# A multi-stage graph and expert kernel: the four experts' outputs made during the edge sort and weighed after the gates are known

## The chip, the core and the metric

The kernel runs on one core of one Trainium2 chip. The metric is the device time of one execution in microseconds. The engines are TensorE (PE; its weight loads are listed apart as PEld), VectorE (DVE), ScalarE (ACT), GpSimd (POOL) and SyncE (SP, which here only issues DMAs).

## What is computed

The input is x of 128 x 128 x 128 (128 blocks of 128 rows of 128 numbers), with an adjacency for each block. Four layers follow one another, each added to its input: dense graph attention with a Gelu; a mixture of four experts whose gates come from a graph attention over 524,288 edges between all 16,384 rows; a grouped graph convolution; and a mixture of sixteen experts of which two are chosen. The change touches the second layer, cut here to what matters:

```python
x = x + _L0_ffn_ref(_layernorm(x), ...)          # inside it, x is the normalised input, M rows of 128
h = (x_flat @ W_gat).reshape(M, HEADS, NUM_EXPERTS)
src, dst = edges and self loops
e = leaky_relu(a_src[src] + a_dst[dst]); alpha = softmax of e over the edges of one dst
agg = segment_sum(h[src] * alpha, dst) + b_gat
scores = _layernorm(agg, ln_gamma, ln_beta).reshape(M, HEADS, NUM_EXPERTS).mean(1)
topk_s, topk_i = top_k(scores, 2); w = softmax(topk_s)
for ei in range(NUM_EXPERTS):                    # 4 experts, hidden width 256
    g = where(topk_i == ei, w, 0.0).sum(-1)
    hh = gelu(x @ W1[ei] + b1[ei])
    out = out + g[..., None] * (hh @ W2[ei] + b2[ei])
```

The experts' products need only x; the gates g need the whole way over the edges.

## The kernel before, in words

`build` calls one function per stage. Each stage is a block with a program for every engine; engines wait for one another by semaphores, and between stages all engines meet at a barrier. The order within an engine is the order of the code. K.X holds x (128 partitions, 128 blocks of 128 numbers), K.Y a second array of that size.

- `gelu_and_projection_stage` goes over the 128 blocks four at a time (U = 4, 32 turns). In a turn DVE normalises four blocks into `gp_y`, PE turns them into `gp_ps_T`, ACT copies them to `gp_yT` (L398), PE projects them (L390), and DVE takes the result a turn later (L439). ACT also takes the square root (L401) and the Gelu (L405) of other blocks in the same turn. X is written to DRAM (`rows_between`) on the way.
- `table_stage` splits the projected rows into parts. From here to `combine_stage` X is not read: it is loaded from DRAM again there.
- `sort_stage` sorts the 524,288 edge keys, 4096 in each of 128 partitions. DVE does all exchanges (L585, L586, L593, L594). The first part sorts inside the partitions. Then come seven rounds of two crossings each: PE turns the keys by 32 transposes per crossing (L653), ACT copies them back to the keys (L663), DVE does the exchanges. Behind the second crossing of a round stand twelve exchange steps over whole rows. SP loads the edges at the start and stores the sorted keys at the end. POOL has nothing to do.
- Then the stages over the sorted edges (`find_stage`, `rows_stage`, `sums_stage`) and `combine_stage`, which ends in the scores `K.gates4`; `top2_stage` makes the gates of them and loads the four experts' weights.
- `experts_stage` (tiles `x_`; in the changed kernel the tiles `x_W` are the same weights): for each four blocks, DVE normalises the rows, PE turns rows and gates, and for each of four experts PE makes the first products (`x_ps_h`, L1615, 512 columns), ACT the Gelu with the bias (`x_hid`, L1677), PE the second products (`x_ps_o`, L1602), and DVE adds them to X with the gate as a factor (L1756). The bias of the second layer is a small product of the gates with `B2` (`x_ps_b`, L1610). SP loads the next stage's weights and adjacencies (`gc_`) meanwhile.

A product of 32-bit numbers counts twice in the trace's instructions, a transpose once.

## Time and profile before

| | |
|---|---|
| runs of the kernel | 6356.43 us median of 3 (6347.15 to 6368.24) |
| the profiled execution | 6364.19 us |
| its span, first to last instruction | 6362.3 us |
| busy: DVE, PE, ACT, POOL | 4460.7, 3051.1, 2119.1, 1904.3 us |
| mean granted TensorE clock | 0.640 of full speed |

Busy shares of the whole span say little here, as every stage has another engine that sets its pace; they are read stage by stage. The granted clock has two levels, 0.5 (1.2 GHz) and 1.0 (2.4 GHz); a value between them is a mean over a stretch.

### The profile page before, as it was taken

The numbers are of one execution on the slowest core, as the hardware profiler recorded it, in microseconds if no ns is written. First come the engines' busy times: TensorE is split into PE (matmuls) and PEld (weight loads), VectorE is DVE, ScalarE is ACT, GpSimd is POOL, SyncE is SP. The second block draws the span as 40 slices with busy tenths as digits, with TensorE's granted clock in tenths as the row PEclk, the third lists the DMA queues.
The fourth block names the chain that finished last, engine by engine and source line by source line (L and its number), as shares of the span: only waits on it lengthen the run. The fifth ranks groups of instructions, "written<-read, shape, count | busy, mean of one in ns | idle before, by whom it ended". The sixth has DMA issues, their size and how long they took to land. (4 is left out here: it accounts for less than half of the span.)

```text
span 6362.3 us, 100891 instructions
## 1 busy us (share of the span) xinstructions
PE 3051.1 (48%) x32420; PEld 2683.1 (42%) x32421; DVE 4460.7 (70%) x8502; ACT 2119.1 (33%) x3586; POOL 1904.3 (30%) x1654
## 2 busy tenths in 40 slices
PE   4633000111003333377777777771899784339700
PEld 3522000110003333376676777761666574238600
DVE  7677899889546777688888888877444455753366
ACT  4744000110000000166666666662444342114300
POOL 3022000000347200165555555550000003750176
PEclk8855555555555555566666565665999896569855
DMA  3000000000128889611111111122000001138722
GB/s 113 0 28 28 26 0 0 0 0 0 36 56 283 299 303 307 223 41 40 40 40 40 40 41 40 40 39 66 15 0 0 11 1 46 51 115 264 213 76 73
DMA packets 330643, 482.77 MB, mean 76 GB/s; under 512 B 51327, under 2 KB 254389, under 8 KB 309444
## 3 DMA queue, kind: packets, MB, share of 16 engines
q1 hardware_dynamic: 144724, 297.07, 14.0%
q0 software_dynamic: 62192, 110.85, 7.0%
q10 hardware_dynamic: 123648, 73.94, 3.8%
q8 instruction: 31, 0.51, 0.0%
q14 instruction: 48, 0.39, 0.0%
HBM read 362.86 MB, written 115.55 MB: 75 GB/s over the span
## 5 line engine op out<-in xcount | busy, mean ns | idle before, releaser
L1127 POOL DMA_INDIRECT su_got<-unit_rows,su_src x768 | 968.0, 1260 | 1233.7 <-ACTq L1188 557.6
L1142 PE MATMUL su_ps_t<-ident_b,su_hot 128*128 128x128 bf16 x6144 | 700.6, 298 | 427.2 <-DVE su_hot L1237 299.8
L1142 PEld LDWEIGHTS su_ps_t<-ident_b,su_hot 128*128 128x128 bf16 x6144 | 597.2, 161 | 504.0 <-issue 311.0
L1194 ACT ACTIVATE su_turned<-su_ps_t 128x1024 bf16<-128x1024 bf16 x768 | 740.8, 1016 | 59.1 <-PE su_ps_t L1142 59.1
L1004 PE MATMUL ro_ps<-parts,ro_hot 128*128 x5120 | 289.8, 234 | 448.3 <-DVE ro_hot L1031 448.3
L653 PE MATMUL so_ps<-const,so_keys 128*128 128x128 f32 x448 | 78.9, 359 | 883.1 <-DVEq L616 774.5
L1237 DVE TENSOR_TENSOR su_hot<-su_places,su_local 128x2048 bf16<-128x2048 bf16 x384 | 470.4, 1225 | 36.7
L1004 PEld LDWEIGHTS ro_ps<-parts,ro_hot 128*128 128x128 bf16 x5120 | 265.0, 127 | 473.4 <-issue 472.3
L653 PEld LDWEIGHTS so_ps<-const,so_keys 128*128 128x128 f32 x448 | 75.3, 193 | 886.6 <-DVEq L616 776.0
L744 POOL DMA_INDIRECT fi_probe<-sorted_keys,fi_chunk_idx x129 | 123.2, 955 | 1074.4 <-DVEq L829 1033.6
L1161 PE MATMUL su_ps_s<-su_parts,su_hot 128*128 128x60 bf16 x6144 | 416.5, 242 | 7.4 <-DVEq L1285 7.4
L1161 PEld LDWEIGHTS su_ps_s<-su_parts,su_hot 128*128 128x128 bf16 x6144 | 411.8, 167 | 7.6 <-DVEq L1285 7.6
L1037 DVE TENSOR_REDUCE ro_rows<-ro_ps 128x640 f32<-128x1920 f32 x160 | 344.5, 2154 | 96.8 <-DMA unit_rows<-ro_rows 96.7
L2546 POOL DMA_INDIRECT cl_got<-expert_results,place x256 | 254.9, 996 | 416.0 <-PEq L2502 338.3
L1756 DVE SCALAR_TENSOR_TENSOR X<-x_ps_o,x_g,X 128x128 f32 (+1 forms) x512 | 144.2, 345 | 318.7 <-PE x_ps_o L1602 314.1
L663 ACT ACTIVATE so_keys<-so_ps 128x512 f32<-128x512 f32 x112 | 62.1, 601 | 902.5 <-PE so_ps L653 902.2
L585 DVE TENSOR_TENSOR so_keys<-so_keys 128x2048 f32<-128x2048 f32 (+1 forms) x152 | 288.6, 1899 | 60.3 <-ACT so_keys L663 50.8
L1602 PEld LDWEIGHTS x_ps_o<-x_W,x_hid 128*128 128x128 f32 x2048 | 256.9, 199 | 121.2 <-ACT x_hid L1677 75.8
L1602 PE MATMUL x_ps_o<-x_W,x_hid 128*128 128x128 f32 x2048 | 264.4, 285 | 49.7 <-ACT x_hid L1677 49.7
L586 DVE TENSOR_TENSOR so_keys<-so_keys 128x2048 f32<-128x2048 f32 (+1 forms) x152 | 287.6, 1892 | 0.0
L2145 POOL DMA_INDIRECT expert_rows<-R,place x256 | 254.1, 992 | 103.2 <-issue 78.3
L1031 DVE TENSOR_SCALAR ro_hot<-ro_lows,const 128x4096 bf16<-128x4096 bf16 x160 | 206.4, 1290 | 110.1 <-DMA ro_lows<-src_low 109.7
(431 smaller groups left out, 7294.0 us busy)
## 6 DMA issues: line engine op xcount, KB each, us to landing
ro_lows<-src_low SPq DMA_DIRECT2D x160, 1024.0 KB
unit_rows<-ro_rows ACTq DMA_DIRECT2D x160, 336.0 KB
ce_w<-in_fpack SPq DMA_DIRECT2D x144, 321.0 KB, 4.1
ce_x<-expert_rows SPq DMA_DIRECT2D x144, 128.0 KB, 3.5
expert_results<-ce_out ACTq DMA_DIRECT2D x144, 128.0 KB, 3.7
su_got<-unit_rows,su_src POOLq DMA_INDIRECT x768
rows_between<-X SPq DMA_DIRECT2D x32, 256.0 KB, 2.0
out_x<-cl_z SPq DMA_DIRECT2D x32, 256.0 KB, 2.2
```

The costliest lines, as they stand in the source:

```text
L585: dve.tensor_tensor(o[:, :, 0, :], a[:, :, 0, :], a[:, :, 1, :], ALU.min)
L586: dve.tensor_tensor(o[:, :, 1, :], a[:, :, 0, :], a[:, :, 1, :], ALU.max)
L1004: ins = pe.matmul(ps[u][:, t * RUN + n, 0:3 * ROW], hot[u][:, t * RUN + n, :], K.parts[:, bass.ds(src[t], 1), :].rearrange("p a c -> p (a ...
L1037: dve.tensor_reduce(rows[u][:, :, :, 0:ROW].rearrange("e t k c -> e (t k) c"), ps[u][:, :, 0:3 * ROW].rearrange("e n (s c) -> e n c s", s= ...
L1127: pool.indirect_dma_start(got[u][:, t, :, :].rearrange("e k c -> e (k c)"), None, D["rows"], bass.IndirectOffsetOnAxis(ap=src[u][:, t:t + ...
L1142: ins = pe.transpose(ps_t[t % 2][:, r, :], hot[u][:, :, t * RUN + r], K.ident_b[:, :])
L1161: ins = pe.matmul(ps_s[u][:, t, 0:3 * ROW], hot[u][:, :, t * RUN + r], parts[u][:, t * RUN + r, :], start=r == 0, stop=r == RUN - 1)
L1194: act.activation(turned[:, t * RUN:(t + 1) * RUN, :], ps_t[t % 2][:, :, :], ACT.Copy).then_inc(t_used, 1)
L1237: dve.tensor_tensor(hot[u][:, :, part], places[:, :, part], local[:, part].unsqueeze(1).to_broadcast([P, P, N // 2]), ALU.is_equal).then_i ...
L1602: ins = pe.matmul(ps_o[e % 2][:, u, :], hid[e % 2][:, c, u * P:(u + 1) * P], W2[:, e % E, c, :], start=c == 0, stop=c == C2 - 1)
L2145: pool.indirect_dma_start(D["slots"], bass.IndirectOffsetOnAxis(ap=K.place[:, b, c:c + 1], axis=0), K.R[:, b, :], None).then_inc(sent, 16)
L2546: pool.indirect_dma_start(got[it % R][:, u, c, :], None, D["results"], bass.IndirectOffsetOnAxis(ap=K.place[:, U * it + u, c:c + 1], axis= ...
```

## The change

The four experts' outputs, without gates and without the second bias, are computed in `sort_stage` by PE and ACT and stored to DRAM (`outputs_of_four`); `experts_stage` gives way to `weigh_experts_stage`, which loads them again, weighs them with the gates, and adds them to X. For this the Gelu stage keeps the normalised rows, turned, in K.Y (one more ACT copy in a turn); the keys and the edge arrays of the sort lie in X's place; the turned keys have four PSUM banks instead of eight; the experts' weights are loaded in the sort, and the next stage's weights behind the last row load of the new stage. Of the 32 groups of four blocks, 18 are put ahead of the first crossing and two behind every second crossing. In the new stage DVE weighs experts 0 and 1 itself; ACT scales the outputs of experts 2 and 3, and PE adds these two and the bias product in PSUM, the first two by products with the identity.

```diff
             def turn(it, k):
                 if alive(it - 5):
                     act.wait_ge(yT_done, it - 4)
+                    act.activation(K.Y[:, bass.ds(U * (it - 5), U), :], ps_T[:, :, :], ACT.Copy)
                     act.activation(yT[:, :, :], ps_T[:, :, :], ACT.Copy).then_inc(yT_ready, 1)
                 if alive(it) or alive(it - 3):
                     act.wait_ge(stats_done, it + 1)
...
-def sort_stage(nc, K, D):
+def sort_stage(nc, K, D, V):
...
-        keys = [sb("keys0", [P, CH]), sb("keys1", [P, CH])]
-        s_in, d_in = sb("s_in", [P, CH], I32), sb("d_in", [P, CH], I32)
-        ps = ctx.enter_context(nc.psum_tensor("so_ps", [P, CH], F32))
...
+        places = K.X[:, :, :].rearrange("p b f -> p (b f)").rearrange("p (s c) -> p s c", c=CH)
+        keys = [places[:, 0, :], places[:, 1, :]]
+        s_in, d_in = places[:, 2, :].bitcast(I32), places[:, 3, :].bitcast(I32)
+        RING = 4
+        C2 = HID // P
+        UNITS = STEPS * GE
+        hid = [sb(f"hid{k}", [P, C2, U * P]) for k in range(2)]
+        result = [sb(f"result{k}", [P, U * F]) for k in range(RING)]
+        ps = ctx.enter_context(nc.psum_tensor("so_ps", [P, RING, 4 * P], F32))
+        ps_h = [ctx.enter_context(nc.psum_tensor(f"so_ps_h{c}", [P, U * P], F32)) for c in range(C2)]
+        ps_o = [ctx.enter_context(nc.psum_tensor(f"so_ps_o{k}", [P, U, F], F32)) for k in range(2)]
...
+        first = STEPS - 2 * (CROSS // 2)
+        spare = {0: range(0, first)}
+        for x in range(1, CROSS, 2):
+            spare[x + 1] = range(first + x - 1, first + x + 1)
...
             sp.dma_start(s_in[:, :], D["src_col"]).then_inc(loaded, 16)
             sp.dma_start(d_in[:, :], D["dst_col"]).then_inc(loaded, 16)
+            bring(sp, weights_in, V.loads)
+            for n in range(UNITS):
+                sp.wait_ge(o_taken, n + 1)
+                sp.dma_start(D["expert_out"][n // GE, :, n % GE, :], result[n % RING][:, :]).then_inc(kept[n % RING], 16)
+            for k in range(RING):
+                sp.wait_ge(kept[k], 16 * (UNITS // RING))
             sp.wait_ge(sorted_ready, 1)
             sp.dma_start(D["sorted"].rearrange("(p c) -> p c", p=P), keys[final][:, :]).then_inc(stored, 16)
             sp.wait_ge(stored, 16)
...
         @block.tensor
         def _(pe):
-            for x in range(CROSS):
-                for c in range(ROWS_A):
-                    if c % 16 == 0:
-                        pe.wait_ge(half_ready, 2 * x + c // 16 + 1)
-                    if c % 4 == 0 and x:
-                        pe.wait_ge(taken, 8 * (x - 1) + c // 4 + 1)
-                    ins = pe.transpose(ps[:, c * P:(c + 1) * P], keys[plan[x]][:, c * P:(c + 1) * P], K.ident)
-                    if c % 4 == 3:
-                        ins.then_inc(turned, 1)
+            def second(n):
+                pe.wait_ge(h_ready, C2 * (n + 1))
+                at_least(pe, o_taken, n - 1)
+                for u in range(U):
+                    for c in range(C2):
+                        ins = pe.matmul(ps_o[n % 2][:, u, :], hid[n % 2][:, c, u * P:(u + 1) * P],
+                                        V.W2[:, n % GE, c, :], start=c == 0, stop=c == C2 - 1)
+                ins.then_inc(o_done, 1)
+            def experts(b):
+                rows = K.Y[:, U * b:U * (b + 1), :].rearrange("p u n -> p (u n)")
+                for n in range(GE * b, GE * (b + 1)):
+                    for c in range(C2):
+                        at_least(pe, h_ready, C2 * (n - 1) + c + 1)
+                        pe.matmul(ps_h[c][:, :], V.W1[:, n % GE, c * P:(c + 1) * P], rows, start=True,
+                                  stop=True).then_inc(h_done, 1)
+                    if n:
+                        second(n - 1)
+            pe.wait_ge(weights_in, 16 * len(V.loads))
+            for x in range(CROSS + 1):
+                for b in spare.get(x, ()):
+                    experts(b)
+                if x == CROSS:
+                    break
+                for n in range(ROWS_A // 4):
+                    if n % 4 == 0:
+                        pe.wait_ge(half_ready, 2 * x + n // 4 + 1)
+                    at_least(pe, taken, 8 * x + n - RING + 1)
+                    for c in range(4):
+                        ins = pe.transpose(ps[:, n % RING, c * P:(c + 1) * P],
+                                           keys[plan[x]][:, (4 * n + c) * P:(4 * n + c + 1) * P], K.ident)
+                    ins.then_inc(turned, 1)
+            second(UNITS - 1)
         @block.scalar
         def _(act):
-            for x in range(CROSS):
+            def take(n):
+                act.wait_ge(o_done, n + 1)
+                at_least(act, kept[n % RING], 16 * (n // RING))
+                act.activation(result[n % RING][:, :], ps_o[n % 2][:, :, :].rearrange("p u f -> p (u f)"),
+                               ACT.Copy).then_inc(o_taken, 1)
+            def experts(b):
+                for n in range(GE * b, GE * (b + 1)):
+                    for c in range(C2):
+                        act.wait_ge(h_done, C2 * n + c + 1)
+                        at_least(act, o_done, n - 1)
+                        act.activation(hid[n % 2][:, c, :], ps_h[c][:, :], ACT.Gelu,
+                                       bias=V.B1[:, n % GE, c:c + 1]).then_inc(h_ready, 1)
+                    if n:
+                        take(n - 1)
+            act.wait_ge(weights_in, 16 * len(V.loads))
+            for x in range(CROSS + 1):
+                for b in spare.get(x, ()):
+                    experts(b)
+                if x == CROSS:
+                    break
                 for n in range(8):
                     part = slice(n * 4 * P, (n + 1) * 4 * P)
                     act.wait_ge(turned, 8 * x + n + 1)
-                    act.activation(keys[1 - plan[x]][:, part], ps[:, part], ACT.Copy).then_inc(taken, 1)
+                    act.activation(keys[1 - plan[x]][:, part], ps[:, n % RING, :], ACT.Copy).then_inc(taken, 1)
+            take(UNITS - 1)
...
-def experts_stage(nc, K, D, tag, E, V, func, gates=None, router=None, affine=None, ahead=()):
...
+def weigh_experts_stage(nc, K, D, V, ahead):
...
+        rows = [sb(f"rows{k}", [P, GE, U, F]) for k in range(RING)]
+        scaled, gT = [sb(f"scaled{k}", [P, 2, U, F]) for k in range(2)], [sb(f"gT{k}", [GE, U, P]) for k in range(2)]
+        ps_g, ps_s = [pb(f"ps_g{k}", [P, U, P]) for k in range(2)], [pb(f"ps_s{k}", [P, U, F]) for k in range(2)]
...
         @block.sync
         def _(sp):
+            for b in range(STEPS):
+                at_least(sp, added, b - RING + 1)
+                at_least(sp, scaled_ready, b - RING + 1)
+                sp.dma_start(rows[b % RING][:, :, :, :].rearrange("p e u f -> p (e u f)"),
+                             D["expert_out"][b].rearrange("p e c -> p (e c)")).then_inc(rows_in[b % RING], 16)
+            bring(sp, ahead_in, ahead)
         @block.tensor
+            def turn_gates(b):
+                at_least(pe, gT_ready, b - 1)
                 for u in range(U):
+                    ins = pe.transpose(ps_g[b % 2][0:GE, u, :], K.gates4[:, U * b + u, :], K.ident)
+                ins.then_inc(gT_done, 1)
+            turn_gates(0)
+            for b in range(STEPS):
+                if b + 1 < STEPS:
+                    turn_gates(b + 1)
+                pe.wait_ge(scaled_ready, b + 1)
+                pe.wait_ge(gT_ready, b + 1)
+                at_least(pe, added, b - 1)
+                pe.matmul(ps_s[b % 2][:, :, :], K.ident, scaled[b % 2][:, 0, :, :], start=True, stop=False)
                 for u in range(U):
+                    pe.matmul(ps_s[b % 2][:, u, :], gT[b % 2][:, u, :], V.B2[:, :], start=False, stop=False)
+                ins = pe.matmul(ps_s[b % 2][:, :, :], K.ident, scaled[b % 2][:, 1, :, :], start=False, stop=True)
+                ins.then_inc(summed, 1)
         @block.scalar
         def _(act):
+            def copy_gates(b):
+                act.wait_ge(gT_done, b + 1)
+                at_least(act, summed, b - 1)
+                act.activation(gT[b % 2][:, :, :], ps_g[b % 2][0:GE, :, :], ACT.Copy).then_inc(gT_ready, 1)
+            copy_gates(0)
+            for b in range(STEPS):
+                if b + 1 < STEPS:
+                    copy_gates(b + 1)
+                act.wait_ge(rows_in[b % RING], 16 * (b // RING + 1))
+                at_least(act, summed, b - 1)
+                for e in range(2):
+                    for u in range(U):
+                        ins = act.activation(scaled[b % 2][:, e, u, :], rows[b % RING][:, 2 + e, u, :], ACT.Copy,
+                                             scale=K.gates4[:, U * b + u, 2 + e:3 + e])
+                ins.then_inc(scaled_ready, 1)
         @block.vector
         def _(dve):
+            def add(b):
+                dve.wait_ge(summed, b + 1)
+                X = K.X[:, U * b:U * (b + 1), :]
+                dve.tensor_tensor(X, X, ps_s[b % 2][:, :, :], ALU.add).then_inc(added, 1)
+            for b in range(STEPS):
+                dve.wait_ge(rows_in[b % RING], 16 * (b // RING + 1))
+                for e in range(2):
                     for u in range(U):
+                        X = K.X[:, U * b + u, :]
+                        dve.scalar_tensor_tensor(out=X, in0=rows[b % RING][:, e, u, :],
+                                                 scalar=K.gates4[:, U * b + u, e:e + 1], in1=X, op0=ALU.mult,
+                                                 op1=ALU.add)
+                    dve.drain()
+                if b:
+                    add(b - 1)
+            add(STEPS - 1)
+            dve.drain()
...
+        D["expert_out"] = nc.dram_tensor("outputs_of_four", [STEPS, P, GE, U * F], F32, kind="Internal").ap()
...
-                K.parts = rows.enter_context(nc.sbuf_tensor("parts", [P, B, 3 * ROW], BF16))
-                with nc.sbuf_tensor("zeros", [P, TQ * P], F32) as K.zeros:
-                    with nc.sbuf_tensor("Y", [P, B, F], F32) as K.Y:
+                rb = lambda n, s, d=F32: rows.enter_context(nc.sbuf_tensor(n, s, d))
+                K.parts = rb("parts", [P, B, 3 * ROW], BF16)
+                K.tail = rb("chunk_tail", [P, ROWS_A])
+                with nc.sbuf_tensor("Y", [P, B, F], F32) as K.Y:
+                    with nc.sbuf_tensor("zeros", [P, TQ * P], F32) as K.zeros:
                         dense_attention_stage(nc, K, D)
                         gat_weights_stage(nc, K, D)
                         gelu_and_projection_stage(nc, K, D)
                     table_stage(nc, K, D)
-                rb = lambda n, s, d=F32: rows.enter_context(nc.sbuf_tensor(n, s, d))
-                K.tail, K.dst_turned = rb("chunk_tail", [P, ROWS_A]), rb("dst_turned", [P, NQ * P, RUN])
+                    with ExitStack() as held:
+                        X4 = expert_weights(nc, held, "x4_", GE, D["W1"], D["b1"], D["W2"])
+                        sort_stage(nc, K, D, X4)
+                K.dst_turned = rb("dst_turned", [P, NQ * P, RUN])
                 K.unit_at, K.unit_step = rb("unit_at", [P, B], I32), rb("unit_step", [P, B])
-                sort_stage(nc, K, D)
...
         with ExitStack() as held:
-            X4 = expert_weights(nc, held, "x4_", GE, D["W1"], D["b1"], D["W2"], D["b2"])
-            top2_stage(nc, K, K.gates4, GE, "t4_", X4.loads)
+            V4 = Buffers()
+            V4.B2 = held.enter_context(nc.sbuf_tensor("B2", [GE, F], F32))
+            top2_stage(nc, K, K.gates4, GE, "t4_", [(V4.B2[:, :], D["b2"])])
             CV = gcn_weights(nc, held, D)
-            experts_stage(nc, K, D, "x4_", GE, X4, ACT.Gelu, gates=K.gates4, ahead=CV.loads)
+            weigh_experts_stage(nc, K, D, V4, CV.loads)
             grouped_gcn_stage(nc, K, D, CV)
```

Lines of the changed kernel stand under other numbers than before. On PE, in the sort, the only rows before are the transposes of all fourteen crossings (`so_ps<-const,so_keys`), between the entry and the exit of the stage:

```order
L383 COMPARE_AND_BRANCH
L327 UNCONDITIONAL_BRANCH
L645 UNCONDITIONAL_BRANCH
L653 MATMUL so_ps<-const,so_keys 128x128 x448
L529 UNCONDITIONAL_BRANCH
```

Now, at the first round (`so_ps_h` is the first product from the rows in Y, `so_ps_o` the second one, `so_ps<-const,X` the transposes of two crossings, from the keys in X):

```order
L688 MATMUL so_ps_h<-Y,x_W 128x512 x2
L679 MATMUL so_ps_o<-x_W,so_hid 128x128 x8
L704 MATMUL so_ps<-const,X 128x128 x64
L688 MATMUL so_ps_h<-Y,x_W 128x512 x2
L679 MATMUL so_ps_o<-x_W,so_hid 128x128 x8
```

All of a stretch's units stand ahead of the next round's transposes on PE, so these would wait for a late unit. On ACT, in the loop of the Gelu stage, a turn before (`gp_yT` the copy that PE's projection needs, `gp_std` the roots, `gp_post` the Gelu):

```order
L398 ACTIVATE gp_yT<-gp_ps_T 128x512
L400 REGISTER_ALU
L401 ACT_TABLE_LOAD
L401 ACTIVATE gp_std<-gp_mv,eps 128x8
L404 REGISTER_ALU
L405 ACT_TABLE_LOAD
L405 ACTIVATE gp_post<-gp_pre 128x512
```

and now:

```order
L399 ISA
L399 ACTIVATE Y<-gp_ps_T 128x512
L400 ACTIVATE gp_yT<-gp_ps_T 128x512
L402 REGISTER_ALU
L403 ACT_TABLE_LOAD
L403 ACTIVATE gp_std<-gp_mv,eps 128x8
L406 REGISTER_ALU
L407 ACT_TABLE_LOAD
L407 ACTIVATE gp_post<-gp_pre 128x512
```

The copy to Y stands ahead of the one that was there. On PE, in the stage behind the gates, a step of four blocks before (from the transposes of the next rows on):

```order
L1579 MATMUL x_ps_T<-const,x_y 128x128 x4
L1592 MATMUL x_ps_b<-const,x_g 4x128 x4
L1615 MATMUL x_ps_h<-x_yT,x_W 128x512 x2
L1598 REGISTER_ALU
L1602 MATMUL x_ps_o<-x_W,x_hid 128x128 x8
L1610 MATMUL x_ps_b<-x_B,x_gT 128x128 x4
```

and now, one turn (`we_ps_g` the turned gates of the next turn, `we_ps_s` the sum of the two scaled outputs and the bias):

```order
L1592 MATMUL we_ps_g<-const,gates 4x128 x4
L1602 MATMUL we_ps_s<-we_scaled,const 128x512
L1604 MATMUL we_ps_s<-B,we_gT 128x128 x4
L1605 MATMUL we_ps_s<-we_scaled,const 128x512
L1592 MATMUL we_ps_g<-const,gates 4x128 x4
```

The turning of the gates of turn b+1 stands ahead of the sum of turn b and behind that of turn b-1.

## Rows read from the trace of the kernel before

**Rows 1.** Stretches: length, busy us of each engine, granted clock, DMA share, GB/s.

```profile
652.30:1068.50 416.20, 0.00 (x0) 0.00 (x0) 397.53 (x300) 0.00 (x0) 0.00 (x0) 0.50 0.02 10
...
4456.30:5060.90 604.60, 549.06 (x3072) 400.88 (x3072) 247.68 (x960) 285.14 (x416) 6.23 (x32) 0.96 0.02 4
```

**Rows 2.** Timeline, experts, PE at the high clock: start us, us, instruction.

```profile
5038.20 0.60 PE L1592 MATMUL x_ps_b<-const,x_g 128*4 128x128 f32 x4
...
5042.23 1.15 PE L1610 MATMUL x_ps_b<-x_B,x_gT 4*128 4x128 f32 x8
...
5046.92 1.88 PE L1615 MATMUL x_ps_h<-x_yT,x_W 128*128 128x512 f32 x4
...
5048.64 1.95 PE L1602 MATMUL x_ps_o<-x_W,x_hid 128*128 128x128 f32 x16
...
5050.42 1.88 PE L1615 MATMUL x_ps_h<-x_yT,x_W 128*128 128x512 f32 x4
```

**Rows 3.** Timeline, PE, the experts' first products, at the low clock.

```profile
4460.80 1.06 PE L1592 MATMUL x_ps_b<-const,x_g 128*4 128x128 f32 x4
...
4462.62 2.04 PE L1610 MATMUL x_ps_b<-x_B,x_gT 4*128 4x128 f32 x8 [0.77 <-ACT x_gT L1655]
```

**Rows 4.** Timeline, PE in the sort: first and third crossing, idle before.

```profile
1068.54 5.27 PE L653 MATMUL so_ps<-const,so_keys 128*128 128x128 f32 x32 [432.38 <-DVEq L616]
...
1136.64 5.34 PE L653 MATMUL so_ps<-const,so_keys 128*128 128x128 f32 x32 [57.02 <-DVEq L616]
```

**Rows 5.** Timeline, DVE in a crossing beside PE and ACT, and behind it.

```profile
1379.36 1.23 DVE L585 TENSOR_TENSOR so_keys<-so_keys 128x1024 f32<-128x1024 f32 x1 [3.02 <-ACT so_keys L663]
...
1381.64 1.22 DVE L585 TENSOR_TENSOR so_keys<-so_keys 128x1024 f32<-128x1024 f32 x1
```

**Rows 6.** DMA issues by line: KB each, us from issue to landing.

```profile
so_d_in<-in_dst_col SPq DMA_DIRECT2D x1, 2048.0 KB, 11.8
...
const<-in_consts SPq DMA_DIRECT2D x1, 1050.5 KB, 5.0
...
rows_between<-X SPq DMA_DIRECT2D x32, 256.0 KB, 2.0
```

**Rows 7.** Timeline, Gelu stage: two turns, idle time and releaser in brackets.

```profile
485.13 0.24 DVE L439 COPY TA<-gp_ps_o 128x80 f32 x1 [0.32 <-issue]
...
491.27 0.60 ACT L398 ACTIVATE gp_yT<-gp_ps_T 128x512 f32<-128x512 f32 x1 [4.16 <-PE gp_ps_T L386]
...
491.92 1.90 PE L390 MATMUL gp_ps_o<-wgat,gp_yT 128*128 128x24 f32 x8 [0.69 <-ACT gp_yT L398]
...
493.98 0.24 DVE L439 COPY TA<-gp_ps_o 128x80 f32 x1 [0.39 <-PE gp_ps_o L390]
```

**Rows 8.** Groups by line: count, busy us, mean ns of one, idle before.

```profile
L1677 ACT ACTIVATE x_hid<-x_ps_h,x_B 128x512 f32<-128x512 f32 x256 | 158.5, 685 | 158.2 <-PE x_ps_h L1615 157.8
...
L1199 ACT ACTIVATE su_msg<-su_both 128x128 f32<-128x128 f32 x192 | 59.1, 308 | 3.2 <-DVE su_both L1259 3.2
...
L1756 DVE SCALAR_TENSOR_TENSOR X<-x_ps_o,x_g,X 128x128 f32 (+1 forms) x512 | 144.2, 345 | 318.7 <-PE x_ps_o L1602 314.1 <-issue 2.9
...
L1743 DVE TENSOR_TENSOR X<-X,x_ps_b 128x512 f32 (+1 forms) x32 | 22.0, 688 | 17.3 <-issue 10.6 <-PE x_ps_b L1610 4.9
```

**Rows 9.** Timeline, PE in the attention stage, behind two pauses.

```profile
97.55 2.07 PE L203 MATMUL ga_ps_out<-ga_Wh,ga_probT 128*128 128x128 f32 x8 [4.09 <-DVE ga_probT L292]
...
106.68 1.16 PE L203 MATMUL ga_ps_out<-ga_Wh,ga_probT 128*128 128x128 f32 x8 [2.13 <-DVE ga_probT L292]
```

**Rows 10.** Stretches of 2 us there, columns as in the first group.

```profile
96.00:98.00 2.00, 0.46 (x2) 0.46 (x3) 1.43 (x4) 1.99 (x6) 0.00 (x0) 0.50 0.00 0
...
102.00:104.00 2.00, 2.00 (x18) 2.00 (x18) 1.53 (x9) 1.17 (x2) 0.00 (x0) 0.90 0.00 0
...
106.00:108.00 2.00, 1.32 (x9) 1.19 (x10) 0.83 (x4) 1.87 (x4) 0.00 (x0) 1.00 0.00 0
```

**Rows 11.** Timeline, SP's queue in the experts' stage: its last loads.

```profile
4472.89 6.83 SPq L88 DMA_DIRECT2D gc_adjt<-in_adjT  x10
```

More of the change, by code:

```diff
@@ L1472, in _, with expert_weights @@
             dve.drain()
-def expert_weights(nc, ctx, tag, E, w1, b1, w2, b2):
+def expert_weights(nc, ctx, tag, E, w1, b1, w2):
     sb = lambda n, s: ctx.enter_context(nc.sbuf_tensor(tag + n, s, F32))
@@ L1627, in _ @@
-            at_least(pe, w_in, 16 * loads)
-            transpose_rows(0, 0)
-            if router:
-                score(0, 0)
-            transpose_gates(0, 0)
-            step(0, 0, former=False)
-            with pe.Fori(0, STEPS // 2 - 1) as i:
-                step(2 * i + 1, 1)
-                step(2 * i + 2, 0)
-            step(last, 1, more=False)
-            second(last, E - 1)
+                    ins = pe.transpose(ps_g[b % 2][0:GE, u, :], K.gates4[:, U * b + u, :], K.ident)
```

252 lines of the change are left out of this document (13 added, 239 removed).

## The prediction

> **What bounds the kernel now.** I read first the table of stretches, to see what each stage pays for. Stages end in a barrier of all engines, so a microsecond taken from a stage's own last chain is a microsecond of the span, and nothing leaks from one stage into the next. Two stretches matter [rows 1]. From 652.3 to 1068.5 us the sort builds its keys and sorts inside the partitions: VectorE (DVE) is busy 397.5 of 416.2 us and TensorE (PE) does nothing at all. From 4456.3 to 5060.9 us the four experts run: PE is busy 549 of 604.6 us at a granted clock of 0.96, DVE only 248. So one stage is bound by DVE with PE empty, the other by PE. The timeline of the experts shows the price of one unit (one expert, four blocks of rows): the first product at 5046.92, the next unit's at 5050.42, so 3.50 us, of which 1.72 us is the wide product and 1.78 us the second one, back to back [rows 2]. Then PE alone in the sort: 432.38 us empty before the first crossing, and 57.02 us before the third [rows 4]; the third is the first of seven such stretches (twelve exchange steps each, the last one after the last crossing).
>
> **The removed stage.** All of 4456.3 to 5060.9 us goes: 604.6 us [rows 1].
>
> **Experts under the sort.** PE does 128 units in the order "wide products of unit n, second products of n-1". At 3.50 us that is 72 units = 252 us in the first stretch and 8 units = 28 us in each later one. The weights come behind the keys on SP's queue. The second key array lands 11.8 us after its issue [rows 6], just behind the stretch's start, so at about 664.5 us; 1 MB more, at the 5.0 us of the constants' load [rows 6], is there by 670 at the latest. 670 + 252 + some 3 us for a start at the low clock = 925, and the first crossing begins at 1068.5 [rows 4]: 143 us to spare. Each later stretch needs 28 + 3 = 31 us of 57 [rows 4]. ScalarE (ACT) does two Gelus and one copy per unit: at most 2 x 0.685 + 0.60 = 1.97 us [rows 7, 8], below 3.50, and the crossings' copies stand before each stretch's units in its program. Nothing of this ends last, if DVE is not slowed. The crossing shows DVE beside both other engines: an exchange of 128x1024 takes 1.23 us while PE and ACT work on the keys, and 1.22 us after [rows 5]. Cost taken: 0. The four banks left for the turned keys cost nothing either, while PE's four transposes are no faster than ACT's copy of 0.60 us; should PE run into ACT, ACT was already what ended that crossing. If the cover is gone, the price is the rival "late crossing". The 128 stores have the shape of the spill of X, 256 KB in 2.0 us [rows 6], one per 3.5 us, with four units' time (14 us) before a buffer is wanted again: 0. Behind a store SP holds only the next store and, at the end, the sorted keys, which come 55 us after the last stretch began.
>
> **The copy in the Gelu stage.** ACT makes a second 0.60 us copy, ahead of the one that PE's projection waits for. In every other turn DVE already waits for that projection: ACT copies at 491.27, PE projects 491.92 to 493.82, DVE takes the result at 493.98 after 0.39 us of waiting [rows 7]. There all of it is paid. In the turns between, DVE takes it at 485.13 after 0.32 us that no projection caused [rows 7], so most of the 0.6 is slack; I take 0.1. 16 x (0.62 + 0.1) = 12 us; bounds 0 (the turns re-phase) and 32 x 0.62 = 20.
>
> **The new stage.** Its four sides per turn of four blocks:
> - The load is 1 MB; 5.0 us for the constants' 1050 KB [rows 6], and four buffers ahead. Hidden, but the first: it was nowhere issued earlier, so about 6 us at the start.
> - DVE: 8 x 0.345 + 0.69 = 3.4 us at most [rows 8].
> - ACT: a copy of the gates (512 wide, 0.6) and 8 scalings of 128x128. A single activation of that size takes 308 ns [rows 8]; in a row they overlap somewhat (158.5 us for 256 Gelus is 0.62 each, for 0.685 alone) [rows 8]. I take 2.0 us for the eight, bounds 1.9 and 8 x 0.308 = 2.5. Sum 2.6.
> - PE: 4 gate transposes 0.60; the wide sums with the identity are two products of the shape of the first layer, 1.72 together; 8 short ones for the bias 1.08 (1.15 less the tail) [rows 2]. Sum 3.4 us at the high clock. At the low one 1.06 for the transposes and 2.04 for the bias [rows 3], and 3.4 for the wide ones: 6.5.
>
> These do not overlap as the doubled buffers suggest. ACT's copy of the gates for turn b+1 waits for the sum of turn b-1, and stands ahead of the scalings of turn b, on which PE's sum of turn b waits. So every turn is a ring: PE sums, PE turns the next gates, ACT copies, ACT scales, PE sums. The period is PE plus ACT plus three hand-overs of about 0.06 us (ACT's copy ends at 491.87, PE begins at 491.92 [rows 7]): 3.4 + 2.6 + 0.2 = 6.2 us at the high clock, 6.5 + 2.8 = 9.3 at the low one. PE stands still for 2.8 us in each turn, and the clock decides. The attention stage has such pauses: after 4.09 us of waiting, PE begins at 97.55 with 8 products in 2.07 us; after 2.13 us the same 8 take 1.16 [rows 9]. The granted clock reads 0.50 at 96 to 98 us, 0.90 at 102 to 104, and still 1.00 after the shorter pause [rows 10]. So 4.09 us cost the clock, 2.13 did not, and it came back some 4.8 us into the work (a mean of 0.90 from 102 to 104 is a rise at 102.4). A pause of 2.8 us, repeated and as long as nearly half of the turn, I put on the losing side: 4.8 us at the low clock do 2.4 of the 3.4 us, 1.0 remains at the high one, so PE takes 5.8 and the turn 8.5 us. 32 x 8.5 = 272, with the start of 6 and a last addition of 1: 279 us.
>
> The Trainium skill, "TensorE: Matmul & The Clock Gate", section "HAM oscillation — how this bites in real kernels", says that a loop of matmuls that waits for its operands in each turn can be throttled again in each wait and begin each turn cold. By it the turn would be the one just taken; a reading of the 2.13 us pause as typical would give 6.2 us a turn and 205 us for the stage. This trace shows both sides and leaves it open.
>
> The weights of the next stage were loaded at the start of the old one, and its last list of loads was issued by 4472.89 + 6.83 = 4479.7 [rows 11], 23.4 us after the stage began. Now they stand on SP behind the last row load, which waits for turn 27's addition, four turns (34 us) from the end. 23.4 and a few for landing fit; at 6.2 us a turn (25 us) some 3 us would stick out.
>
> **Sum.** The profiled execution took 6364.2 us (span 6362.3). 6364.2 - 604.6 + 279 + 12 = 6050.6. The median of the runs shown lies 7.8 lower, so 6042 is predicted. 0.3% of this kernel (19 us) is about what a measurement can tell from no change.
>
> **Rivals.**
> - The clock stays high in the new stage: 6.2 us a turn, 198 + 7 us. For it: the pause of 2.13 us that cost nothing. Against it: 2.8 is longer and comes every turn. 6356.4 - 604.6 + 205 + 12 = 5969.
> - The clock is low in all of it: 9.3 us a turn, or 9.8 with scalings of 2.5; 298 to 314 and 7. Time 6069 to 6085. For it: the turns' rhythm may never give the clock back before the work is over. Against it: it came back within 4.8 us, and PE has 6.5 us to do.
> - Late crossing, that is, the change does only a part of what it says: PE runs at the low clock under the sort, 7.0 us a unit. 72 x 7.0 = 504 us from 670 is 1174, 106 us late; the later stretches (56 of 57 us) just fit. 6042 + 106 = 6148. Against it: the same products ran back to back at 0.96 in the old stage [rows 1], with nothing else asked of ACT than here.
> - Slower than before: the ring of four result buffers throttles the units to the pace of the stores. With u us a unit the lateness is 72u - 398 in the first stretch and 7 x (8u - 57) in the others, 128u - 797; it eats the gain of 314 from u = 8.7 on, which wants stores that land 35 us after issue. The 2.0 us of the same shape [rows 6] speaks against it; at u = 10 the kernel would take 6042 + 483 = 6525.
>
> **Chances and range.** The forecast 0.58 (6005 to 6075 by its own bounds: turns of 7.6 to 9.3 us); high clock 0.15; low clock 0.18; late crossing 0.05; slower 0.03; a gain eaten to within 0.3% 0.01. The range takes in the first three with the bounds of the copy's cost (0 to 20) and of the scalings: 5960 to 6110. It leaves out some 0.09 at the late crossing and beyond, and the tails of the two clock cases, some 0.08. Faster by more than 0.3%: 0.96.
>
> **What would show it.** In the profile of the changed kernel: the first wide product of the sort at about 670 us and PE empty again from about 925 to the first crossing, which still starts near 1080 (12 us later for the Gelu stage); every later stretch with PE busy for its first 31 us; DVE's exchanges unchanged; the stage with `we_` tiles 270 to 290 us long, with PE's waits on ACT's scalings and ACT's on PE's sums both in every turn, DVE waiting for both, and a granted clock between 0.5 and 1. The prediction is wrong if the clock in that stage is at one level throughout, if the scalings cost other than 0.2 to 0.31 us, if a crossing waits for PE's units, or if the exchanges slow beside the new traffic (1% is 4 us in the first stretch alone, where DVE is busy 397.5 us [rows 1]).

## The result: 6090.8 us, and where the forecast was short

The changed kernel takes 6090.76 us (median; 6084.25 to 6092.8), the kernel before took 6359.91 beside it. The ratio is 0.9577, with an interval of 0.9558 to 0.9595: faster, as forecast, but 49 us above the forecast of 6042, and inside the range. The profiled execution took 6092.8 us with a span of 6090.8; the span of before was 6362.3, so 271.5 us were won. Where a kernel below was run once, one time is given; repeated runs of one kernel lay up to 21 us apart (before: 6347.15 to 6368.24).

The stretches come first, with the columns of [rows 1]: the sort up to its first crossing, and the new stage.

```profile
662.20:1079.60 417.40, 252.40 (x1424) 182.08 (x1424) 397.73 (x300) 142.68 (x216) 0.00 (x0) 0.80 0.16 58
4473.70:4787.90 314.20, 217.28 (x512) 103.62 (x512) 92.31 (x288) 93.61 (x288) 0.00 (x0) 0.53 0.34 114
```

In the sort PE now works 252.4 us where it did nothing, and DVE's busy time is what it was (397.73 us for 397.53). The stage that took 604.6 us is replaced by one of 314.2 us, and there the granted clock is 0.53. That is the result in two lines: the work under the sort cost next to nothing (0.8 us, see the sum below), and the new stage ran at the low clock for nearly all of its time.

PE in the sort of the changed kernel, on the timeline (second products of two units that follow each other, then the first and the third crossing):

```profile
684.50 1.95 PE L679 MATMUL so_ps_o<-x_W,so_hid 128*128 128x128 f32 x16
...
688.01 1.95 PE L679 MATMUL so_ps_o<-x_W,so_hid 128*128 128x128 f32 x16
...
1079.64 5.89 PE L704 MATMUL so_ps<-const,X 128*128 128x128 f32 x32 [147.95 <-DVEq L643]
...
1147.88 5.90 PE L704 MATMUL so_ps<-const,X 128*128 128x128 f32 x32 [28.98 <-DVEq L643]
```

A unit takes 3.51 us from one second product to the next. Ahead of the crossings PE is still idle, and what it waits for is DVE, as in [rows 4]: 147.95 us are left of 432.38, and 28.98 of 57.02. No crossing waits for the experts. The costliest exchange of DVE (152 instructions) has a mean of 1899 ns in both kernels.

One turn of the Gelu stage. ACT's new copy stands at 484.80, the one that PE needs at 485.29:

```profile
484.80 0.60 ACT L399 ACTIVATE Y<-gp_ps_T 128x512 f32 x1 [4.69 <-PE gp_ps_T L386]
...
485.29 0.59 ACT L400 ACTIVATE gp_yT<-gp_ps_T 128x512 f32<-128x512 f32 x1
...
485.93 1.91 PE L390 MATMUL gp_ps_o<-wgat,gp_yT 128*128 128x24 f32 x8 [1.29 <-ACT gp_yT L400]
...
488.01 0.24 DVE L441 COPY TA<-gp_ps_o 128x80 f32 x1 [0.40 <-PE gp_ps_o L390]
```

DVE now waits for the projection in this turn too. The stage's end moves from 637.4 to 647.3 us, 9.9 us for a forecast of 12.

One turn of the new stage, PE and ACT on the timeline:

```profile
4639.35 2.07 PE L1602 MATMUL we_ps_s<-we_scaled,const 128*128 128x512 f32 x2 [3.01 <-ACT we_scaled L1623]
...
4641.35 2.07 PE L1604 MATMUL we_ps_s<-B,we_gT 4*128 4x128 f32 x8
...
4643.36 2.08 PE L1605 MATMUL we_ps_s<-we_scaled,const 128*128 128x512 f32 x2
...
4645.22 1.06 PE L1592 MATMUL we_ps_g<-const,gates 128*4 128x128 f32 x4
...
4646.32 0.59 ACT L1613 ACTIVATE we_gT<-we_ps_g 4x512 f32<-4x512 f32 x1 [7.02 <-PE we_ps_g L1592]
4646.81 2.43 ACT L1623 ACTIVATE we_scaled<-we_rows,gates 128x128 f32<-128x128 f32 x8
...
4649.30 2.08 PE L1602 MATMUL we_ps_s<-we_scaled,const 128*128 128x512 f32 x2 [3.01 <-ACT we_scaled L1623]
```

Read the brackets. PE waits 3.01 us for ACT's scalings, ACT waits 7.02 us for PE's turned gates: two engines that take turns. PE works from 4639.35 to 4646.28 (6.93 us), ACT to 4649.24 (2.96 us), and the next turn begins at 4649.30, 9.95 us after this one. The stretches of 2 us show the clock across the turn before, whose work PE begins at 4629.40:

```profile
4629.40 2.08 PE L1602 MATMUL we_ps_s<-we_scaled,const 128*128 128x512 f32 x2 [3.01 <-ACT we_scaled L1623]
...
4630.00:4632.00 2.00, 2.00 (x5) 0.59 (x3) 0.00 (x0) 0.00 (x0) 0.00 (x0) 0.50 0.23 94
...
4634.00:4636.00 2.00, 2.00 (x6) 0.52 (x4) 0.48 (x1) 0.00 (x0) 0.00 (x0) 0.50 0.00 0
```

After 6.6 us of work without a gap it still reads 0.50, the lower of the two levels (1.2 GHz). Of the 32 turns 28 begin at it. Ahead of the other four the clock came up only as PE's work of the turn before ended or later, and it was gone again within 2 us of work; the first wide product of one of them shows it:

```profile
4619.88 1.65 PE L1602 MATMUL we_ps_s<-we_scaled,const 128*128 128x512 f32 x2 [3.01 <-ACT we_scaled L1623]
```

That, and the high clock from some 4784 us to the stage's end, is why the mean is 0.53 and not 0.50.

The sum by stages: 604.6 us gone and 314.2 come, 9.9 in the Gelu stage, 0.8 more up to the end of the sort, 6.7 in the stages between the sort and the new stage, and 1.5 behind it: -604.6 + 314.2 + 9.9 + 0.8 + 6.7 + 1.5 = -271.5. The 0.8 us are lost at the start of the sort: DVE's first instruction begins 13.2 us after the stage's first load is issued, 12.3 in the kernel before. The 8.2 us (6.7 and 1.5) lie in stages whose code is the same. The new stage begins at 4463.1 us in one and at 4475.2 in another of the kernels below that don't differ up to there, so I read them as scatter.

### The profile page after: what moved, and what is told of

The parts are those of the page before. It is cut to its first block and busy times, and to the rows that moved or that the text cites. A ratio compares the mean times of both kernels' runs of the same rounds, so it can differ in the third digit from the quotient of the medians.

```text
span 6090.8 us, 99966 instructions
## 1 busy us (share of the span) xinstructions
PE 3154.1 (52%) x32420; PEld 2700.1 (44%) x32421; DVE 4303.6 (71%) x7830; ACT 2197.0 (36%) x3874; POOL 1908.5 (31%) x1622
## 5 line engine op out<-in xcount | busy, mean ns | idle before, releaser
L612 DVE TENSOR_TENSOR X<-X 128x2048 f32<-128x2048 f32 (+1 forms) x152 | 288.6, 1899 | 59.5 <-ACT X L736 50.0
L704 PE MATMUL so_ps<-const,X 128*128 128x128 f32 x448 | 80.0, 362 | 428.8 <-DVEq L643 322.2
L1089 ACT ACTIVATE ro_rows<-dst_turned 128x32 f32 (+1 forms) x160 | 43.3, 271 | 696.1 <-DMA unit_rows<-ro_rows 547.7
L613 DVE TENSOR_TENSOR X<-X 128x2048 f32<-128x2048 f32 (+1 forms) x152 | 287.4, 1891 | 0.0
L1283 ACT ACTIVATE su_parts<-su_msg 128x640 bf16<-128x640 f32 x192 | 142.3, 741 | 394.5 <-DVEq L1354 394.5
L679 PEld LDWEIGHTS so_ps_o<-x_W,so_hid 128*128 128x128 f32 x2048 | 248.6, 192 | 60.7 <-issue 60.7
L704 PEld LDWEIGHTS so_ps<-const,X 128*128 128x128 f32 x448 | 76.5, 195 | 432.0 <-DVEq L643 323.5
L688 PE MATMUL so_ps_h<-Y,x_W 128*128 128x512 f32 x512 | 242.5, 596 | 33.2 <-DMA x_W<-in_W 32.4
```

The source lines that it names most:

```text
L612: dve.tensor_tensor(o[:, :, 0, :], a[:, :, 0, :], a[:, :, 1, :], ALU.min)
L613: dve.tensor_tensor(o[:, :, 1, :], a[:, :, 0, :], a[:, :, 1, :], ALU.max)
L679: ins = pe.matmul(ps_o[n % 2][:, u, :], hid[n % 2][:, c, u * P:(u + 1) * P], V.W2[:, n % GE, c, :], start=c == 0, stop=c == C2 - 1)
```

## Experiments

**The order of ACT in the new stage.** The ring theory says that the turn is PE plus ACT only because the next gates' copy stands ahead of the scalings.

```
-                if b + 1 < STEPS:
-                    copy_gates(b + 1)
                 act.wait_ge(rows_in[b % RING], 16 * (b // RING + 1))
...
                 ins.then_inc(scaled_ready, 1)
+                if b + 1 < STEPS:
+                    copy_gates(b + 1)
```

> ACT's copy of the next gates stands behind the scalings instead of ahead of them; nothing else is changed. Ring theory (each turn of 9.94 us is PE's 6.9 us at the low clock plus ACT's 3.0 us, one after the other): ACT scales the next turn while PE sums this one, so the turn falls to PE's work alone. At the low clock 6.9 us, a stage of some 227 us and a time near 6004; if PE, now without pauses, also gets its high clock, 3.5 us, a stage of 118 to 130 us (the next stage's loads stick out by some 10) and a time near 5905. Rival, the loads of 1 MB a turn or VectorE set the turn: 9.9 us as before, 6091.

Measured: 5913.7 us (5910.97 to 5920.56), ratio to before 0.9298 (0.9282 to 0.9313), so 177 us below the changed kernel with nothing but the order of one copy changed, 9 above the 5905 expected with the high clock. The timeline of one turn, and of the end of the stage:

```profile
4541.25 1.02 PE L1602 MATMUL we_ps_s<-we_scaled,const 128*128 128x512 f32 x2
...
4541.94 2.43 ACT L1621 ACTIVATE we_scaled<-we_rows,gates 128x128 f32<-128x128 f32 x8
...
4544.68 1.02 PE L1602 MATMUL we_ps_s<-we_scaled,const 128*128 128x512 f32 x2
...
4595.84 0.69 DVE L1632 TENSOR_TENSOR X<-X,we_ps_s 128x512 f32<-128x512 f32 x1 [2.59 <-PE we_ps_s L1605]
4601.96 6.99 SPq L88 DMA_DIRECT2D gc_adjt<-in_adjT  x10
4610.87 1.00 SPq L1711 DMA_DIRECT2D gc_rows<-X  x1
```

and one of its stretches:

```profile
4500.00:4550.00 50.00, 50.00 (x236) 27.76 (x234) 42.08 (x133) 42.61 (x132) 0.00 (x0) 1.00 0.87 307
```

The turn is 3.43 us. PE is busy all of the time, at clock 1.00, and ACT scales beside it. The loads carry 307 GB/s where 114 were enough before, so they did not limit the changed kernel, nor did DVE. The stage takes 135.7 us, of which 14.3 lie between the last addition's end (4596.53) and the next stage (4610.87), while SP still issues that stage's loads: what hid these in the changed kernel was the slow turn.

**The clock alone.** To tell the clock from the order, PE's pause is filled and the order left as it is.

```
+        warm, ps_w, warm_ready = sb("warm", [P, U, F]), pb("ps_w", [P, U, F]), sem("warm_ready")
...
+                for _ in range(3):
+                    pe.matmul(ps_w[:, :, :], K.ident, warm[:, :, :], start=True, stop=True)
                 pe.wait_ge(scaled_ready, b + 1)
```

> Three more wide products of zeros, into a bank of their own that nobody reads, stand on PE after the turned gates, where it waits for ACT. Theory that the pause of 3.0 us in each turn keeps PE at the low clock: with the pauses filled the clock reads 1.0, the three products (2.6 us) lie beside ACT's copy and scalings, and the turn is 6.2 to 6.4 us although PE does more: a stage of 205 to 212 us, time near 5986. Rival, the clock is low for another reason: the products cost 2.0 us each in place of a pause of 3.0, the turn is 12.9 us, the stage 415 us, time near 6190.

Measured: 5995.2 us (5993.12 to 5996.61), ratio 0.9423 (0.9408 to 0.9439). PE does more and the kernel is 96 us faster (expected 5986, with turns of 6.2 to 6.4 us). The whole stage as one stretch, in this kernel:

```profile
4473.60:4694.80 221.20, 202.48 (x704) 95.46 (x704) 92.32 (x288) 93.61 (x288) 0.53 (x1) 0.99 0.48 163
```

At clock 0.99 it takes 221.2 us. The ring is still there: PE 3.7 us and ACT 2.9 us in a turn of 6.7. So the lower level cost 93 us of the 314.2.

**PE's part, ACT's part.** First the four products for the biases are left out, then four of ACT's eight scalings.

```
-                for u in range(U):
-                    pe.matmul(ps_s[b % 2][:, u, :], gT[b % 2][:, u, :], V.B2[:, :], start=False, stop=False)
```

> The four products that add the experts' second biases are left out (so the biases are missing from the output). Ring theory: PE's part of the turn falls by the 1.85 us that they take at the low clock, the turn from 9.94 to 8.1 us, the stage by 59 us, time near 6032. If ACT or the loads set the turn: 9.9 us and 6091.

```
-                ins = pe.matmul(ps_s[b % 2][:, :, :], K.ident, scaled[b % 2][:, 1, :, :], start=False, stop=True)
+                ins = pe.matmul(ps_s[b % 2][:, :, :], K.ident, rows[b % RING][:, 3, :, :], start=False, stop=True)
...
-                for e in range(2):
+                for e in range(1):
```

> ACT makes four scalings a turn instead of eight; the second wide product reads the fourth expert's rows as they were loaded (so that expert is not weighed by its gate). PE's work is the same. Ring theory at the low clock: the turn falls by 4 x 0.29 = 1.2 us to 8.8, the stage by 37 us, time near 6054; if the shorter pause (1.8 us for 3.0) lets the clock up, 5.0 us a turn, 165 us, time near 5942. If PE alone or the loads set the turn: 9.9 us and 6091.

Measured, one run each: 5994.63 without the biases (96 us less, more than the 59 of the theory at a constant clock), 6024.78 with four scalings (66 less, between its two figures). Both parts of the ring count, so neither the loads nor PE nor ACT alone set the turn. In the kernel with four scalings a turn at the low clock is 8.78 us, the forecast 8.8 (two starts of PE):

```profile
4591.65 2.08 PE L1602 MATMUL we_ps_s<-we_scaled,const 128*128 128x512 f32 x2 [1.84 <-ACT we_scaled L1623]
...
4600.43 2.08 PE L1602 MATMUL we_ps_s<-we_scaled,const 128*128 128x512 f32 x2 [1.84 <-ACT we_scaled L1623]
```

The surprise is the other kernel. One turn of it, without the biases, on PE:

```profile
4596.20 2.08 PE L1602 MATMUL we_ps_s<-we_scaled,const 128*128 128x512 f32 x2 [3.01 <-ACT we_scaled L1621]
...
4598.07 1.51 PE L1603 MATMUL we_ps_s<-we_scaled,const 128*128 128x512 f32 x2
...
4599.42 0.60 PE L1592 MATMUL we_ps_g<-const,gates 128*4 128x128 f32 x4
```

The pause is the same 3.01 us, and the first product starts at the low clock as before, but here the clock comes back: the second wide product takes 1.51 us for 2.08, and the gates 0.60 for 1.06. The mean clock is 0.74 over the stage, where PE does less work. With four scalings the pause is shorter, 1.84 us, and the clock is lower, 0.59. The length of the pause alone doesn't explain this.

**Products of four rows.** The biases' products differ from the others in one thing: they have 4 rows, not 128 (the 4x128 in their row). They are now made 128 high with rows of zeros, which adds nothing to the sums.

```
-        gT = [sb(f"gT{k}", [GE, U, P]) for k in range(2)]
+        gT = [sb(f"gT{k}", [P, U, P]) for k in range(2)]
+        tall, tall_ready = sb("tall", [P, F]), sem("tall_ready")
...
+            for t in (*gT, tall):
+                pool.memset(t[:, :] if t is tall else t[:, :, :], 0.0)
+            pool.drain()
+            pool.tensor_copy(tall[0:GE, :], V.B2[:, :]).then_inc(tall_ready, 1)
...
-                    pe.matmul(ps_s[b % 2][:, u, :], gT[b % 2][:, u, :], V.B2[:, :], start=False, stop=False)
+                    pe.matmul(ps_s[b % 2][:, u, :], gT[b % 2][:, u, :], tall[:, :], start=False, stop=False)
```

> The changed kernel with the four products for the biases made 128 rows high in place of 4: the rows behind the four experts' are zeros in both operands, the sums are the same, and ACT's order and its waits are as they were. Where the biases were left out, the clock came back within some 3.2 us of work behind the same pause of 3.0 us; in the changed kernel it does not in 6.9 us of work. Theory that the products of four rows between the wide ones are what keeps it away: it comes back as there, 3.2 us at the low clock and the rest of PE's work (3.4 us in all at the high one) in 1.8 us, the turn falls from 9.9 to some 8.2 us, the stage by 55 us, time near 6036. Rival, the pause in relation to the work is what matters, and the rows are not: 9.9 us a turn and 6091.

Measured: 6013.39 us in one run, 77 below the changed kernel, for 55 expected. PE in two turns:

```profile
4599.37 2.00 PE L1610 MATMUL we_ps_s<-we_scaled,const 128*128 128x512 f32 x2 [3.01 <-ACT we_scaled L1632]
4601.16 1.89 PE L1612 MATMUL we_ps_s<-we_tall,we_gT 128*128 128x128 f32 x8
4602.87 1.04 PE L1613 MATMUL we_ps_s<-we_scaled,const 128*128 128x512 f32 x2
...
4607.36 1.12 PE L1610 MATMUL we_ps_s<-we_scaled,const 128*128 128x512 f32 x2 [3.01 <-ACT we_scaled L1632]
4608.32 1.05 PE L1612 MATMUL we_ps_s<-we_tall,we_gT 128*128 128x128 f32 x8
```

Same number of products, same order, same pause of 3.01 us, and the clock is 0.80 over the stage. One turn begins at the low clock and is back at the high one before its last wide product (1.04 us); the next, after the same pause, is at the high clock from its start. These turns take 8.0 and 6.3 us; others take 7.7, and some 9.2, with the clock low to nearly the end of PE's work. The mean is 7.6, and the stage takes 247.2 us. So it was the four-row products between the wide ones that kept the clock from coming back in most turns of the changed kernel. The pause still costs it in many turns.

**A shorter pause.** One filler instead of three.

> The changed kernel with one wide product of zeros in PE's pause instead of three (2.0 us at the low clock of 3.0 us of pause, 1.1 us at the high one). If a pause of 1.0 us no longer costs the clock: granted clock 1.0 and 6.4 to 6.6 us a turn, as with three, time near 5990. If the clock stays low, the product lies in the pause and costs nothing: 9.9 us a turn, 6091. If the clock comes and goes: between the two, with pauses of 1 to 2 us.

Measured: 6053.65 us in one run, 283.3 us for the stage at a mean clock of 0.67: it comes and goes. The place where it goes, on PE:

```profile
4598.98 1.12 PE L1610 MATMUL we_ps_s<-we_scaled,const 128*128 128x512 f32 x2 [1.52 <-ACT we_scaled L1631]
4600.04 1.65 PE L1612 MATMUL we_ps_s<-B,we_gT 4*128 4x128 f32 x8
4601.62 2.08 PE L1613 MATMUL we_ps_s<-we_scaled,const 128*128 128x512 f32 x2
```

Behind a pause of 1.52 us the wide product at 4598.98 still runs at the high clock (1.12 us), the one at 4601.62 at the low one (2.08), and between them stand the four-row products and no pause. Such pauses and four-row products together are enough to lose the clock in some turns; without pauses (the first experiment) the same four-row products run at 1.00. That the products caused this fall is not shown, as one filler with products of 128 rows was not tried. The attention stage of the kernel before speaks for both sides. Behind 2.13 us, more than the 1.52 here, its products of 128 rows kept the clock [rows 9, 10]. But behind 2.89 us it fell there too while PE worked, with no four-row product about:

```profile
80.54 1.15 PE L203 MATMUL ga_ps_out<-ga_Wh,ga_probT 128*128 128x128 f32 x8 [2.89 <-DVE ga_probT L292]
...
80.00:82.00 2.00, 1.46 (x9) 1.19 (x10) 0.62 (x3) 1.99 (x9) 0.00 (x0) 0.98 0.04 8
82.00:84.00 2.00, 2.00 (x8) 1.47 (x7) 1.81 (x6) 0.06 (x1) 0.00 (x0) 0.50 0.00 0
```

**The copy in the Gelu stage.** ACT's two copies change places, with two banks for the rows that both read.

```
-        ps_T = ctx.enter_context(nc.psum_tensor("gp_ps_T", [P, U, P], F32))
+        ps_T = [ctx.enter_context(nc.psum_tensor(f"gp_ps_T{k}", [P, U, P], F32)) for k in range(2)]
...
-                    act.activation(K.Y[:, bass.ds(U * (it - 5), U), :], ps_T[:, :, :], ACT.Copy)
-                    act.activation(yT[:, :, :], ps_T[:, :, :], ACT.Copy).then_inc(yT_ready, 1)
+                    act.activation(yT[:, :, :], ps_T[1 - k][:, :, :], ACT.Copy).then_inc(yT_ready, 1)
+                    act.activation(K.Y[:, bass.ds(U * (it - 5), U), :], ps_T[1 - k][:, :, :], ACT.Copy)
```

> The Gelu stage of the changed kernel with ACT's two copies in the other order (first the one that PE's projection waits for, then the one into Y), and two banks for the transposed rows, so that PE's next turn has its own. Theory that the second copy costs time only because it stands ahead of the projection: the stage ends some 9.9 us earlier, where it ended before the change (636 us), time near 6081. If the added work of ACT itself costs the time (it then delays the square root behind it): the stage still ends at 641 to 646, 6086 to 6091.

```profile
481.58 0.60 ACT L400 ACTIVATE gp_yT<-gp_ps_T 128x512 f32<-128x512 f32 x1 [4.11 <-PE gp_ps_T L387]
482.07 0.59 ACT L401 ACTIVATE Y<-gp_ps_T 128x512 f32 x1
...
484.82 0.24 DVE L442 COPY TA<-gp_ps_o 128x80 f32 x1 [0.33 <-issue]
```

The second copy now lies beside PE's projection, and DVE waits in this turn for no projection, as in [rows 7]. The stage ends at 637.2 us, where it ended before the change (637.4). So ACT's added work costs nothing there; its place, or the one bank, cost the 9.9 us. Both were changed at once, and the second bank was not tried alone. The single time, 6088.02, is only 2.7 us lower, where 6081 was expected: 6.8 us are left of the 10 at the start of the sums and 2.4 at the end of the new stage, so the scatter of unchanged stages is as large as this gain.

**When the cover is too short.** All 128 units ahead of the first crossing.

```
-        first = STEPS - 2 * (CROSS // 2)
+        first = STEPS
...
-            spare[x + 1] = range(first + x - 1, first + x + 1)
+            spare[x + 1] = ()
```

> The changed kernel with all 128 units of the experts ahead of the first crossing and none in the seven later stretches; the same work. Theory that the experts cost nothing while they fit under VectorE's stretch, and exactly their excess when they don't: they end at 678.5 + 128 x 3.5 = 1127 us, the first crossing begins there instead of at 1080, and as nothing is won in the later stretches (their 28 us lay under VectorE) the time rises by 47 us to 6138. If the units in the later stretches cost something that the profile does not show, less than 47; if the experts slow the exchanges, more.

Measured: 6137.11 us, 46 above the changed kernel. The first crossing:

```profile
1128.38 1.95 PE L679 MATMUL so_ps_o<-x_W,so_hid 128*128 128x128 f32 x16
...
1130.16 3.00 PE L704 MATMUL so_ps<-const,X 128*128 128x128 f32 x26
...
1132.95 1.23 DVE L612 TENSOR_TENSOR X<-X 128x1024 f32<-128x1024 f32 x1 [50.30 <-ACT X L736]
```

PE goes from the experts into the crossing without a pause, 50.5 us later than in the changed kernel, and DVE waits 50.30 us for it; 47 us were forecast. So units under DVE's stretch are free, and each one beyond it costs its 3.5 us; the spread over the later stretches is what makes all 128 free.

**The next stage's loads between the row loads**, on top of the first experiment, and then with the swapped copies too.

```
-            bring(sp, ahead_in, ahead)
+                for to, of in ahead[b - RING:b - RING + 1] if b >= RING else ():
+                    sp.dma_start(to, of).then_inc(ahead_in, 16)
+            for to, of in ahead[STEPS - RING:]:
+                sp.dma_start(to, of).then_inc(ahead_in, 16)
+            sp.wait_ge(ahead_in, 16 * len(ahead))
```

> The kernel with ACT's copy behind the scalings, and the 26 loads for the next stage issued one behind each row load from the fifth on, instead of all behind the last one. Theory that the 15 us between the last addition of the new stage and the first instruction of the next are SP's issues, which no longer fit under four turns of 3.5 us: the next stage follows within 2 us, time 13 us below the kernel with the copy behind alone, near 5901. Rival, the row loads are near the limit of the DMA (a share of 0.87), so that the 2 MB between them stretch the turns: the 13 us come back as 0.3 to 0.4 us a turn, no gain, near 5914.

> The changed kernel with the three edits that the runs so far point to: ACT's copy of the gates behind the scalings, the next stage's loads between the row loads, and the two copies of the Gelu stage in the other order. If the three gains stand side by side: 6091 - 177 - 13 - 10 = 5891. If the loads between stretch the turns: 5904. If the order of the two copies gives nothing either: 5914.

Measured: 5898.86 (5885.42 to 5903.67; ratio 0.927, 0.9256 to 0.9284) and 5893.27 (5886.61 to 5900.75; 0.9257, 0.9244 to 0.927). The medians put the gain of the loads between at 14.8 us, with intervals that just touch (13 was forecast); of the stage's length 9.2 us went, 135.7 to 126.5. In the kernel with all three the stage is this stretch:

```profile
4468.00:4594.10 126.10, 117.03 (x512) 62.66 (x512) 93.54 (x288) 94.42 (x288) 0.00 (x0) 0.94 0.80 285
```

126.1 us, against 135.7 with the order alone: 14 are gone at the end and some 4 come back, since ACT and DVE now wait for rows in some turns behind the first, up to 1.6 and 1.9 us. So both sides of what was expected are there, the loads that no longer stick out and the stretched turns. The swapped copies end the Gelu stage at 635.5 us, but 5.6 us of difference between two intervals that overlap is no measured gain. Against the changed kernel, 5893.27 is 3.2% less (5893.27 / 6090.76 = 0.9676).

## Why the prediction was short, step by step

- **The removed stage and the experts under the sort** came out as forecast, at a cost of 0.8 us to the sort's end, where nothing was put. The weights came later than worked out (first wide product at 678.49 us, forecast 670) and nothing followed from it: 148 us were to spare, forecast 143. The experiment with all units in the first stretch showed the price without cover.
- **The copy in the Gelu stage**: 9.9 us for 12. That it stands ahead of the projection fits the experiment that changed the order, though that gave a second bank as well.
- **The ring** was right, and its ends (PE waiting for ACT in each turn, ACT for PE) are in the trace. Breaking it, which also took away the pauses, was worth 177 us.
- **The step that failed** is the clock in the ring: "it came back some 4.8 us into the work", read from the attention stage, and so 8.5 us a turn (its own terms, 5.8 and 2.8, add up to 8.6). In nearly all turns it did not come back in 6.9 us of work; the turn was 9.95 us and the stage 314.2 us for 279, 35 of the 49 us. The rival "the clock is low in all of it" (9.3 to 9.8 us a turn, 6069 to 6085, given 0.18) is nearly what happened. That the time lies inside the range is owed to this rival, which the range was drawn to hold, not to the turn that was forecast; by the prediction's own sign the stage of 270 to 290 us is not there. The reading was carried over from work of another form: the rows of the attention stage [rows 9, 10] are products of 128 rows, and in the new stage 2.0 of the 6.9 us are products of 4. With these made 128 high the clock did come back, and the turn was 7.6 us in the mean (6.3 to 9.2), below the forecast. The Trainium skill, "TensorE: Matmul & The Clock Gate", section "HAM oscillation — how this bites in real kernels", which the forecast weighed, is right that turns in which PE waits for its operands begin at the low clock (28 of 32 here); here nearly all of them also end at it.
- **Sizes in the ring**: ACT's eight scalings took 2.43 us (2.0 taken, bounds 1.9 to 2.5), a single one 384 ns where [rows 8] has 308 for a plain activation of that size. PE took 6.9 us at the low clock (6.5) and 3.7 at the high one (3.4). At clock 0.99 this made the turn some 6.7 us, not 6.2; the kernel with filled pauses came at 5995 where the rival "the clock stays high" says 5969.
- **What is left** of the 49 us: the profiled execution came out 42 us above its own forecast of 6050.6 (35 new stage, -2 copy, 1 sort, 8 scatter), and the median lies 2.0 us below the profiled execution, where 7.8 were taken over from before (6050.6 less 7.8 is 6042.8, written as 6042).

Open: why three fillers hold the clock at 0.99 and one does not, why the turns with tall products differ (6.3 to 9.2 us), and how much of the fall with one filler is due to the four-row products. The runs show where it stays and where it falls, not more.

## What to carry to other kernels

Follow each doubled buffer around: if the order of one engine puts the next turn's preparation ahead of this turn's work, two engines take turns in spite of two buffers, and moving one instruction can be worth more than lightening either (177 us here; 96 without the biases, 66 with half of the scalings). When a stage alternates between PE and another engine, don't take the clock from another stage's pauses unless its products have the same form; price the turn at both levels and let the range hold both. And what a slow stage hides behind it (14 us of loads' issues here) becomes visible when the stage is made faster, so move it at the same time.

## What the runs showed of the hardware that was not expected

- PE may work 6.9 of every 9.95 us and be at the low clock in nearly all turns, with products of 4 rows in it; with these 128 high the granted clock over the same stage was 0.80 instead of 0.53.
- The clock can fall while PE works: behind a pause of 1.52 us a wide product took 1.12 us ahead of the four-row products and the next one 2.08 us behind them, with no pause between. In the attention stage of before it fell so with products of 128 rows, behind a pause of 2.89 us.
- More work on PE made the kernel 96 us faster, because it kept the clock (three wide products of zeros in each turn).
- An ACT copy with a scale for each partition took 384 ns for 128x128, and eight in a row 2.43 us, one every 0.29 us.
